# The time mixing's results added by VectorE from PSUM in four of eight groups, and seven places reordered

## The chip, the cores and the metric

One NeuronCore of a Trainium2 chip runs the whole program. The metric is the device time of one execution in microseconds. Engines are called TensorE (PE in the rows), VectorE (DVE), ScalarE (ACT), GpSimd (POOL) and SyncE (SP), whose queue issues nearly all plain DMAs.

## The reference

x is 4 sequences of 1024 tokens of 256 channels in f32. A first layernorm feeds two branches; the output is x + s * silu(f).

```
xn = layernorm(x)
# time mixing
xt = layernorm(xn) * ln_w + ln_b;  x_prev = xt one token earlier
K, V, R = (xt*m + x_prev*(1-m)) @ W  for m, W of k, v, r;  R = sigmoid(R)
S_t = S_(t-1) * sigmoid(time_decay) + K_t
s = xn + (R * (S*exp(time_first) + K) * V) @ Wo.T
# experts: 8 of inner width 128, two per token, chosen within the better of two groups of four
scores = sigmoid(xn @ router);  two experts and their normalized weights w
f = sum over the two of w * (silu(xn @ gate) * (xn @ up)) @ down + the same of a shared expert
```

## The kernel before

The 4096 tokens are 32 tiles of 128 (tokens on partitions) and 8 groups of 512. The order on every engine is written by hand, in one block per engine, and semaphores join them. Products that need more than one pass of TensorE's faster f32 form are split: ScalarE rounds an operand to `hi`, VectorE subtracts it to get `lo`, and `product` (lines 1074 to 1078) adds hi*hi, hi*lo and lo*hi.

**Shared stage.** For each group: VectorE takes statistics (`statistics`, `variance`), GpSimd the power (`root`), VectorE refines it (`first_norm`), ScalarE normalizes the rows in place (`set_xn`), TensorE transposes them (`transposes`), ScalarE and VectorE split them (`t_hi`, `t_lo`), TensorE multiplies by the shared expert (`gate_up`) and the router (`logits`), ScalarE takes silu (`set_silu`) and VectorE h (`set_h`). The logits are copied by ScalarE (`keep_logits`), turned by TensorE (`turn_logits`) and read by VectorE (`read_logits`). `shared_group` on each engine sets the order. The weights of the experts are split on the side (`expert_hi`, `expert_lo`), those of Wo by lines 516 and 907.

**Routing.** VectorE alone (`route`, from line 690) chooses experts and gives every token two places in a sorted list of 71 tiles; mixtures and h of the last groups are placed among its operations.

**Mixing.** For each group g, TensorE (`mix_group`) transposes group g + 1, projects K, then R in two halves with the output products of group g - 1 between them (`y_out`), then V. VectorE mixes (`mixture`), scans K over time (`scan`), multiplies by V and R (`finish_rwkv`, lines 943 and 947) and takes the low half (951). ScalarE rounds, scales, takes the sigmoid (`gate_r`) and copies the outputs out of PSUM (`copy_y`, 586), and GpSimd adds the copy to the rows (`add_y`, 416) between its scatters. It may do that only when the rows of the group have been scattered, unchanged, into `sorted_rows` (64 indirect DMAs, line 429, 8 per group). `sorted_rows` is filled before with padding by one large DMA (301). What VectorE has not done for the weights (`route_rest`) and for experts 6 and 7 stands in group 7.

**Experts.** 71 steps on tiles of the sorted list (`step`); results are scattered to `expert_rows` (441).

**Last stage.** Per group, TensorE sums in PSUM the shared expert's product (`shared_part`, 1320) and the first expert's weighted result (`first_part`, 1324), VectorE adds the second (`gate_sum`, 1032), ScalarE takes silu in place, VectorE multiplies by the row (`gate_product`, 1041), GpSimd adds x, and SyncE stores. `group_banks` says where a group's sums lie; TensorE's waits for `gated_set` keep it off banks still in use:

```
if g < 2:
    return bank[:, GT * g:GT * (g + 1), 0:C]
at_ = 2 * ((g + 2) % 4)
...
pe.wait_ge(gated_set, g // 2 if g < 6 else g - 3)
```

## Time and profile before

| | |
|---|---|
| median of 3 runs | 367.03 us (366.66 to 368.02) |
| the profiled execution | 365.86 us, of which the profile's span is 364.1 us |
| TensorE, VectorE busy | 86%, 76% of the span |
| ScalarE, GpSimd busy | 58%, 53% |
| granted TensorE clock, mean | 0.938 of full |
| DMA | 61.59 MB, mean 169 GB/s |

A line of a timeline has start and duration in us, engine, line of the kernel, operation, the tile written and those read, sizes and the count of merged instructions. In brackets stands how long the engine had been idle before and what released it. An f32 matmul shows as two records. The profiled execution lies 1.17 us under the median.

### The profile page before, as it was taken

What the parts mean: (1) busy time and instruction counts of PE and PEld (TensorE: products, weight loads), DVE (VectorE), ACT (ScalarE), POOL (GpSimd) and SP (SyncE); (2) the same over time, 40 slices, a digit from 0 to 9 for tenths busy, and PEclk for the clock granted to TensorE, in tenths of its full rate; (3) what the DMA queues carried; (4) which work ended last, traced back from release to release, by engine and by line L of the source; (5) the groups of instructions that cost most, each with busy time, mean ns of one, the idle gap of its engine ahead of it and who ended that gap; (6) DMA issues with size and microseconds to landing.
All of it is one profiled execution on the core that took longest, in us unless ns stands there. A gap on an engine that the chain in (4) does not pass through costs nothing.

```text
span 364.1 us, 6438 instructions
## 1 busy us (share of the span) xinstructions
PE 313.9 (86%) x1695; PEld 236.5 (65%) x1695; DVE 275.0 (76%) x721; ACT 212.3 (58%) x514; POOL 192.4 (53%) x198
## 2 busy tenths in 40 slices
PE   5499986974999999999985999999999999759950
PEld 5276664532555556566545899999999998537840
DVE  3858888899988989989894678787777885043890
ACT  2689796817848659657412877777777764011230
POOL 3214164006787876877760466666666667102670
PEclk9689998997899999999996999999999999968995
DMA  7988997002222212112132176777677763599453
GB/s 231 375 361 264 291 294 186 1 0 73 103 72 96 81 61 102 58 66 96 71 101 77 44 206 203 227 233 217 194 234 229 226 203 105 153 391 387 165 171 117
DMA packets 44096, 61.59 MB, mean 169 GB/s; under 512 B 4637, under 2 KB 35232, under 8 KB 43808
## 3 DMA queue, kind: packets, MB, share of 16 engines
q1 hardware_dynamic: 37152, 44.32, 39.4%
q0 software_dynamic: 6480, 16.85, 12.6%
q8 instruction: 16, 0.26, 0.3%
q14 instruction: 16, 0.13, 0.1%
q10 hardware_dynamic: 432, 0.02, 0.1%
HBM read 30.76 MB, written 31.33 MB: 171 GB/s over the span
## 4 chain that ended last, share of the span: by engine, by line
PE 57%; DVE 25%; ACT 5%; issue 5%; DMA 4%; POOL 1%; SPq 0%; ACTq 0%; DVEq 0%; POOLq 0%
PE bank L1169 14%; PE bank L1076 9%; PE bank L1077 9%; PE bank L1078 9%; PE bank L1274 5%; PE bank L1324 4%; PE bank L1320 3%; PE bank L1293 2%; DVE stats L798 2%; DMA wx_lo<-expert_rows 2%; DVE in_lo L840 2%; DMA router_f<-router 2%; DVE wx_lo L832 1%; DVE scratch L947 1%; DVE bank L1032 1%
## 5 line engine op out<-in xcount | busy, mean ns | idle before, releaser
L429 POOL DMA_INDIRECT sorted_rows<-rows,place x64 | 67.8, 1060 | 42.9 <-issue 42.6
L441 POOL DMA_INDIRECT expert_rows<-scratch,dest x71 | 69.9, 985 | 37.7 <-issue 22.3
L1169 PE MATMUL bank<-scratch,wa 128*128 128x512 f32 x96 | 45.8, 622 | 2.9 <-DVE scratch L918 2.6
L1076 PE MATMUL bank<-wx_hi,in_hi 128*128 x142 | 46.2, 325 | 0.3 <-DVE in_lo L998 0.3
L998 DVE TENSOR_TENSOR in_lo<-bank,in_hi 128x256 fp32r<-128x256 f32 x71 | 30.0, 422 | 14.3 <-ACT in_hi L653 12.9
L1078 PE MATMUL bank<-wx_hi,in_lo 128*128 x142 | 40.1, 282 | 0.0
L1077 PE MATMUL bank<-wx_lo,in_hi 128*128 x142 | 40.0, 282 | 0.0
L658 ACT ACTIVATE scratch<-bank 128x128 f32<-128x128 f32 x71 | 19.8, 278 | 23.8 <-PE bank L1078 23.8
L1169 PEld LDWEIGHTS bank<-scratch,wa 128*128 128x128 f32 x96 | 18.4, 200 | 22.6 <-issue 19.6
L1169 PE MATMUL bank<-xring,wa 128*128 128x512 f32 x64 | 29.7, 596 | 2.7 <-ACT scratch L579 1.8
L1004 DVE TENSOR_TENSOR scratch<-bank,scratch 128x128 f32<-128x128 f32 x71 | 20.7, 292 | 13.1 <-ACT scratch L658 6.4
L679 ACT ACTIVATE bank<-bank 128x1024 f32<-128x1024 f32 (+1 forms) x9 | 8.2, 913 | 37.6 <-DVE bank L1032 37.6
L1274 PE MATMUL bank<-ident,xring 128*128 128x128 f32 x142 | 27.6, 276 | 2.2 <-DMA xring<-sorted_rows 1.5
L653 ACT CAST in_hi<-bank 128x256 fp32r<-128x256 f32 x71 | 26.6, 375 | 3.5 <-PE bank L1274 3.5
L575 ACT CAST mid_hi<-scratch 128x512 fp32r<-128x512 f32 x16 | 9.9, 619 | 32.0 <-DVE scratch L947 32.0
L1076 PE MATMUL bank<-wo_hi,mid_hi 128*128 128x256 f32 x64 | 24.6, 384 | 4.3 <-DVE mid_lo L951 4.3
L1076 PEld LDWEIGHTS bank<-wx_hi,in_hi 128*128 128x128 f32 x142 | 26.8, 188 | 1.7 <-issue 0.9
L1077 PEld LDWEIGHTS bank<-wx_lo,in_hi 128*128 128x128 f32 x142 | 26.9, 190 | 0.1
L1078 PEld LDWEIGHTS bank<-wx_hi,in_lo 128*128 128x128 f32 x142 | 26.7, 188 | 0.0
L379 POOL TENSOR_TENSOR rstd<-tmp_a,rstd 128x4 f32<-128x4 f32 x8 | 8.7, 1092 | 33.9 <-DVE tmp_a L821 33.9
L1076 PE MATMUL bank<-wx_hi,mid_hi 128*128 x71 | 26.0, 366 | 0.2 <-DVE mid_lo L1008 0.2
L416 POOL TENSOR_TENSOR rows<-scratch,rows 128x1024 f32<-128x1024 f32 x8 | 17.4, 2180 | 16.0 <-ACT scratch L586 15.9
(185 smaller groups left out, 889.5 us busy)
## 6 DMA issues: line engine op xcount, KB each, us to landing
sorted_rows<-pad_row SPq DMA_DIRECT2D x1, 9159.0 KB, 34.3
xring<-sorted_rows SPq DMA_DIRECT2D x71, 129.0 KB, 2.4
rows<-x SPq DMA_DIRECT2D x8, 512.0 KB, 8.6
wx_lo<-expert_rows SPq DMA_DIRECT2D x4, 1024.0 KB, 12.8
scratch<-expert_w SPq DMA_DIRECT2D x2, 1536.0 KB, 12.2
wx_hi<-expert_rows SPq DMA_DIRECT2D x3, 1024.0 KB, 15.1
scratch<-x SPq DMA_DIRECT2D x5, 512.0 KB
out<-scratch SPq DMA_DIRECT2D x5, 512.0 KB, 2.9
```

The lines of the kernel that those rows point to most:

```text
L416: nc.gpsimd.tensor_tensor(row, y_new.rearrange("p (t c) -> p t c", t=GT), row, ALU.add).then_inc(s_set, 1)
L429: nc.gpsimd.indirect_dma_start(sorted_rows, bass.IndirectOffsetOnAxis(ap=place[:, t:t + 1], axis=0), rows[:, t, :], None).then_inc(scatter ...
L441: nc.gpsimd.indirect_dma_start(expert_rows, bass.IndirectOffsetOnAxis(ap=dest[:, r:r + 1], axis=0), yring[:, r % YRING, :], None, bounds_c ...
L653: nc.scalar.copy(in_hi[:, u % 2, 0:C], bank[:, u % 2, 0:C]).then_inc(e_hi_set, 1)
L658: nc.scalar.activation(silu_t[:, (u - 1) % 2, :], bank[:, 2 + (u - 1) % 2, 0:INNER], ACT.Silu).then_inc(e_silu_set, 1)
L998: nc.vector.tensor_tensor(in_lo[:, u % 2, 0:C], bank[:, u % 2, 0:C], f32(in_hi[:, u % 2, 0:C]), ALU.subtract).then_inc(e_lo_set, 1)
L1004: nc.vector.tensor_tensor(h_t[:, (u - 1) % 2, :], bank[:, 2 + (u - 1) % 2, INNER:2 * INNER], silu_t[:, (u - 1) % 2, :], ALU.mult).then_inc ...
L1076: nc.tensor.matmul(out_ap, hi_l, hi_r, start=first_, stop=False)
L1077: nc.tensor.matmul(out_ap, hi_l, lo_r, start=False, stop=False)
L1078: return nc.tensor.matmul(out_ap, lo_l, hi_r, start=False, stop=last_)
L1169: mm = nc.tensor.matmul(bank[:, bank_no, :], wa[:, w, k, d * P:(d + 1) * P], mixed[:, k * GROUP:(k + 1) * GROUP], start=k == 0, stop=k == ...
L1274: mm = nc.tensor.transpose(bank[:, u % 2, k * P:(k + 1) * P], xring[:, slot, k * P:(k + 1) * P], ident[:])
```

## The change

1. **VectorE adds.** For groups 2 to 5 (`BY_DVE`) VectorE adds the outputs to the rows straight from PSUM (`add_y(g, pair)`, two operations of 128x512, ahead of the finish of the next group). ScalarE's two copies and GpSimd's addition of these groups are gone. Groups 0, 1, 6 and 7 stay as they were.
2. **Plain f32.** The outputs of groups 0 and 7 are products of unsplit f32 operands (`halved`). Group 0's rwkv lies in `tables`, and Wo's f32 stays in `scratch`; so it is loaded late, and SyncE's queue waits for five expert subtractions before it, with the padding DMA behind it. Group 7's second half goes to bank 6.
3. **Silu's table** is loaded at the start, by an activation whose result nobody reads; the last group's silu has a buffer of its own.
4. **Shared stage.** TensorE transposes ahead of turning logits, and group 1 ahead of the first logits; VectorE reads logits behind h; ScalarE spreads the four z tiles over groups 2 to 5.
5. **Its end.** Logits of group 6 are read first, then experts 3 and 4 are subtracted; experts 5 to 7 and Wo go to mixing groups 1 to 4.
6. **Weights.** `choose_scores` stands in groups 5 and 6 and `weights` in group 7.
7. **Last stage.** Groups 1 and 2 get banks of their own beside group 0; VectorE multiplies group 0 before it sums group 1.

```diff
+BY_DVE = range(2, 6)
+def halved(g):
+    return 1 <= g < GROUPS - 1
...
-            if g < 2:
-                return bank[:, GT * g:GT * (g + 1), 0:C]
-            at_ = 2 * ((g + 2) % 4)
+            if g == 0:
+                return bank[:, 0:GT, 0:C]
+            at_ = 2 * ((g + 1) % 4)
...
-            sp.dma_start(wo_stage, wo).then_inc(attn_in, 16)
...
+            sp.wait_ge(experts_lo_set, 5)
+            sp.dma_start(wo_f, wo).then_inc(attn_in, 16)
             sp.wait_ge(pad_set, 3)
             sp.wait_ge(wa_in, 16)
...
-                if g >= ADD_LAG:
+                if g >= ADD_LAG and g - ADD_LAG not in BY_DVE:
                     add_y(g - ADD_LAG)
...
+            nc.scalar.activation(unused[:], vec[:, v_first, :], ACT.Silu)
...
             def gate_r(g, k):
                 act.wait_ge(r_done, 2 * g + k + 1)
+                if g >= 1:
+                    act.wait_ge(rwkv_set, 2 * g - 1 + k)
...
-                if before_:
+                if before_ and g - 1 not in BY_DVE:
                     copy_y(g - 1, 0, g == 1)
...
-                if g >= 1:
-                    read_logits(g - 1)
...
                 set_h(g)
+                if g >= 1:
+                    read_logits(g - 1)
...
-            for e in range(3, 6):
-                expert_lo(e)
-            dve.wait_ge(attn_hi_set, 1)
-            nc.vector.tensor_tensor(wo_lo[:], wo_stage, f32(wo_hi[:]), ALU.subtract).then_inc(attn_lo_set, 1)
             read_logits(GROUPS - 2)
+            expert_lo(3)
+            expert_lo(4)
             read_logits(GROUPS - 1)
...
+            def add_y(g, pair):
+                dve.wait_ge(scattered[g], 16 * TOPK * GT)
+                dve.wait_ge(y_done, 2 * g + pair + 1)
+                first_ = g * GT + 2 * pair
+                row = rows[:, first_:first_ + 2, 0:C]
+                nc.vector.tensor_tensor(row, bank[:, 7 if pair == 0 else 0, :].rearrange("p (t c) -> p t c", c=C), row,
+                                        ALU.add).then_inc(y_added, 1)
...
-                elif g == GROUPS - 1:
-                    expert_lo(6)
-                    expert_lo(7)
-                    route_rest(dve, link)
+                elif g == 1:
+                    dve.wait_ge(attn_hi_set, 1)
+                    nc.vector.tensor_tensor(wo_lo[:], wo_f, f32(wo_hi[:]), ALU.subtract).then_inc(attn_lo_set, 1)
+                elif g <= 4:
+                    expert_lo(g + 3)
+                elif g <= 6:
+                    choose_scores(dve, link, g - 5)
+                else:
+                    weights(dve, link)
+                if g - 1 in BY_DVE:
+                    add_y(g - 1, 0)
+                    add_y(g - 1, 1)
                 finish_rwkv(g)
...
-                turn_logits(g)
                 transposes(g + 2)
+                turn_logits(g)
...
+                            mm = nc.tensor.matmul(there, rwkv_of[g][:, k * GROUP + tok.start:k * GROUP + tok.stop],
+                                                  wo_f[:, k, :], start=k == 0, stop=k == KC - 1)
...
                 if s == 0:
-                    pe.wait_ge(rwhi_set, 2 * GROUPS)
-                    pe.wait_ge(rwlo_set, 2 * GROUPS)
+                    pe.wait_ge(rwkv_set, 2 * GROUPS)
                     y_out(GROUPS - 1, 0)
-                    pe.wait_ge(e_lo_set, 1)
                     y_out(GROUPS - 1, 1)
...
-                if g >= 2:
-                    pe.wait_ge(gated_set, g // 2 if g < 6 else g - 3)
+                if g >= 3:
+                    pe.wait_ge(gated_set, max(1, g - 3))
                 for t in range(GT):
-                    if g >= 2:
+                    if g >= 3 or g >= 1 and t % 2 == 1:
                         shared_part(g, t)
```

How the instructions stand at three places follows; each row is a line of the kernel, an operation, the tile written and those read, the size, and the semaphores it waits for.

VectorE in mixing group 3, from the mixtures of group 4 to the multiplications by V and R; before:

```order
L918 SCALAR_TENSOR_TENSOR scratch<-diagonals,rest,scratch 128x512 [waits k_part_set] x2
L918 SCALAR_TENSOR_TENSOR xring<-diagonals,rest,xring 128x512 [waits r_part_set] x2
L943 TENSOR_TENSOR scratch<-scratch,bank 128x512 [waits v_done,k_read]
L947 TENSOR_TENSOR scratch<-scratch 128x512 [waits r_set,v_read]
L943 TENSOR_TENSOR scratch<-scratch,bank 128x512 [waits v_done,k_read]
L947 TENSOR_TENSOR scratch<-scratch 128x512 [waits r_set,v_read]
```


And after the change:

```order
L950 SCALAR_TENSOR_TENSOR scratch<-diagonals,rest,scratch 128x512 [waits k_part_set] x2
L950 SCALAR_TENSOR_TENSOR xring<-diagonals,rest,xring 128x512 [waits r_part_set] x2
L866 TENSOR_TENSOR wx_lo<-scratch,wx_hi 128x768 [waits experts_hi_set]
L1010 TENSOR_TENSOR rows<-bank,rows 128x2x256 [waits y_done,scattered2] x2
L975 TENSOR_TENSOR scratch<-scratch,bank 128x512 [waits v_done,k_read]
L979 TENSOR_TENSOR scratch<-scratch 128x512 [waits r_set,v_read]
L975 TENSOR_TENSOR scratch<-scratch,bank 128x512 [waits v_done,k_read]
L979 TENSOR_TENSOR scratch<-scratch 128x512 [waits r_set,v_read]
```


An expert subtraction and two additions from PSUM, which wait for the scatters of group 2, now stand ahead of the multiplications.

VectorE at the end of the shared stage, from the last split of the rows to the last reading of logits; before:

```order
L840 TENSOR_TENSOR in_lo<-bank,in_hi 128x1024 [waits thi_set]
L832 TENSOR_TENSOR wx_lo<-scratch,wx_hi 128x768 [waits experts_hi_set] x3
L907 TENSOR_TENSOR wo_lo<-h_all,wo_hi 128x512 [waits attn_hi_set]
L853 COPY tables<-bank 128x32 [waits logit_turned]
L855 TENSOR_TENSOR scratch<-bank,tables 128x8x4 [waits logit_low_set]
L853 COPY tables<-bank 128x32 [waits logit_turned]
L855 TENSOR_TENSOR scratch<-bank,tables 128x8x4 [waits logit_low_set]
```


And after the change:

```order
L874 TENSOR_TENSOR in_lo<-bank,in_hi 128x1024 [waits thi_set]
L887 COPY tables<-bank 128x32 [waits logit_turned]
L889 TENSOR_TENSOR scratch<-bank,tables 128x8x4 [waits logit_low_set]
L866 TENSOR_TENSOR wx_lo<-scratch,wx_hi 128x768 [waits experts_hi_set] x2
L887 COPY tables<-bank 128x32 [waits logit_turned]
L889 TENSOR_TENSOR scratch<-bank,tables 128x8x4 [waits logit_low_set]
```


The first reading moved ahead of the subtractions, of which two are left between the readings.

TensorE in the last stage, from the end of group 0 on (`bank<-shared_down` is the shared expert's part, `bank<-wx` the first expert's); before:

```order
L1324 MATMUL bank<-wx_hi,diagonals 128x256 [waits y_first3]
L1324 MATMUL bank<-wx_lo,diagonals 128x256 [waits y_in1]
L1324 MATMUL bank<-wx_lo,diagonals 128x256 x3
L1320 MATMUL bank<-shared_down,h_all 128x256 [waits gated_set]
L1324 MATMUL bank<-wx_hi,diagonals 128x256 [waits y_in2]
L1320 MATMUL bank<-shared_down,h_all 128x256
```


And after the change:

```order
L1389 MATMUL bank<-wx_hi,diagonals 128x256 [waits y_first3]
L1389 MATMUL bank<-wx_lo,diagonals 128x256 [waits y_in1]
L1385 MATMUL bank<-shared_down,h_all 128x256
L1389 MATMUL bank<-wx_lo,diagonals 128x256 x2
L1385 MATMUL bank<-shared_down,h_all 128x256
L1389 MATMUL bank<-wx_lo,diagonals 128x256
L1389 MATMUL bank<-wx_hi,diagonals 128x256 [waits y_in2]
L1385 MATMUL bank<-shared_down,h_all 128x256
L1389 MATMUL bank<-wx_hi,diagonals 128x256 x2
L1385 MATMUL bank<-shared_down,h_all 128x256
L1389 MATMUL bank<-wx_hi,diagonals 128x256
L1385 MATMUL bank<-shared_down,h_all 128x256 [waits gated_set]
L1389 MATMUL bank<-wx_lo,diagonals 128x256 [waits y_in3]
```


The wait for VectorE's product moved from ahead of group 2 to ahead of group 3, and two shared parts each stand within groups 1 and 2.

## Rows read from the trace of the kernel before

**Rows 1.** The page: busy time, share of the span and instructions, by engine.

```profile
PE 313.9 (86%) x1695; PEld 236.5 (65%) x1695; DVE 275.0 (76%) x721; ACT 212.3 (58%) x514; POOL 192.4 (53%) x198
```

**Rows 2.** Timeline, VectorE, shared stage (start, us, engine, line, operation, count, idle before).

```profile
33.00 0.18 DVE L853 COPY tables<-bank 128x32 f32<-128x32 f32 x1
...
33.32 1.39 DVE L798 BATCH_NORM_STATS2 stats<-rows 128x6 f32<-128x256 f32 x4
...
36.79 0.16 DVE L804 TENSOR_TENSOR tmp_b<-rstd 128x4 f32<-128x4 f32 x1 [0.52 <-POOL rstd L379]
```

**Rows 3.** Timeline, ScalarE, group 0 of the shared stage.

```profile
22.50 1.28 ACT L484 ACT_TABLE_LOAD   x1
```

**Rows 4.** Timeline, VectorE and then TensorE, end of the shared stage.

```profile
55.54 2.77 DVE L832 TENSOR_TENSOR wx_lo<-scratch,wx_hi 128x768 fp32r<-128x768 f32 x3
58.23 0.69 DVE L907 TENSOR_TENSOR wo_lo<-h_all,wo_hi 128x512 fp32r<-128x512 f32 x1
...
59.35 0.58 PE L1126 MATMUL bank<-ident,odd_mix_v 16*128 16x16 f32 x4 [2.57 <-DVE scratch L855]
```

**Rows 5.** Timeline, VectorE, within the routing.

```profile
67.47 0.69 DVE L846 TENSOR_TENSOR h_all<-bank,scratch 128x512 f32<-128x512 f32 x1 [1.08 <-ACT scratch L484]
```

**Rows 6.** Timeline, TensorE, mixing groups 5 to 7.

```profile
158.38 3.60 PE L1169 MATMUL bank<-odd_mix_v,wa 128*128 128x512 f32 x8
...
172.40 3.60 PE L1169 MATMUL bank<-xring,wa 128*128 128x512 f32 x8
175.84 5.31 PE L1169 MATMUL bank<-scratch,wa 128*128 128x512 f32 x12
...
182.41 1.88 PE L1169 MATMUL bank<-scratch,wa 128*128 128x512 f32 x4
```

**Rows 7.** Timeline, GpSimd's addition, VectorE's multiplication beside it, and the next groups' wait.

```profile
104.77 2.19 POOL L416 TENSOR_TENSOR rows<-scratch,rows 128x1024 f32<-128x1024 f32 x1
...
105.67 1.85 DVE L947 TENSOR_TENSOR scratch<-scratch 128x512 f32<-128x512 f32 x1
...
174.39 0.69 DVE L943 TENSOR_TENSOR scratch<-scratch,bank 128x512 f32<-128x512 f32 x1 [1.36 <-PE bank L1169]
```

**Rows 8.** Timeline, ScalarE and then TensorE, mixing group 3.

```profile
126.40 0.58 ACT L579 ACTIVATE scratch<-bank 128x512 f32<-128x512 f32 x1
...
127.15 1.93 PE L1169 MATMUL bank<-scratch,wa 128*128 128x512 f32 x4
```

**Rows 9.** DMA issues (bytes, median us to landing), then GpSimd's 1st and 24th scatter.

```profile
sorted_rows<-pad_row SPq DMA_DIRECT2D x1, 9159.0 KB, 34.3
...
sorted_rows<-rows,place POOLq DMA_INDIRECT x64, 2.6
...
83.63 1.24 POOL L429 DMA_INDIRECT sorted_rows<-rows,place  x1 [24.61 <-issue]
...
116.56 1.02 POOL L429 DMA_INDIRECT sorted_rows<-rows,place  x1 [0.30 <-issue]
```

**Rows 10.** Timeline, VectorE and then TensorE, from the last mixing group to the experts.

```profile
184.33 1.82 DVE L832 TENSOR_TENSOR wx_lo<-scratch,wx_hi 128x768 fp32r<-128x768 f32 x2
...
185.55 3.60 PE L1169 MATMUL bank<-odd_mix_v,wa 128*128 128x512 f32 x8
...
195.43 0.55 PE L1076 MATMUL bank<-wo_hi,mid_hi 128*128 128x256 f32 x1 [4.34 <-DVE mid_lo L951]
...
200.08 0.38 PE L1274 MATMUL bank<-ident,xring 128*128 128x128 f32 x2
```

**Rows 11.** Timeline, TensorE, last stage; then one stretch (clock, DMA share, GB/s).

```profile
321.63 3.78 PE L1324 MATMUL bank<-wx_lo,diagonals 128*128 128x256 f32 x8 [1.92 <-DMA wx_lo<-expert_rows]
328.29 0.70 PE L1320 MATMUL bank<-shared_down,h_all 128*128 128x256 f32 x2 [2.88 <-DVE rows L1041]
...
350.37 0.59 PE L1324 MATMUL bank<-wx_lo,diagonals 128*128 128x256 f32 x2
...
324.00:326.00 2.00, 1.41 (x4) 0.59 (x2) 0.56 (x2) 0.00 (x0) 0.00 (x0) 0.61 1.07 391
```

148 lines of the change are left out of this document (86 added, 62 removed).

## The prediction

> **What bounds the kernel now.** I read the page first, then the chain of waits, then the timelines of the engines stage by stage. TensorE is busy 86% of the span and VectorE 76% [rows 1], an average over four unlike stages. In the shared stage (to about 60 us) VectorE, GpSimd, ScalarE and TensorE hand each group of 512 tokens round in a ring, and VectorE is the slowest link. In the routing (60 to 90 us) VectorE works alone down a serial chain. In the mixing (90 to 189 us) TensorE never stops: V of group 5 starts at 158.38 and V of group 6 at 172.40, a period of 14.02 us [rows 6]. Then TensorE stands still at the seam to the experts and waits 4.34 us for VectorE's low halves [rows 10]. The experts' 107 us are TensorE's and are not edited. In the last stage TensorE waits 2.88 us once for a product of VectorE's and then runs dry of nothing until its end at 350.8 [rows 11]. So I look for what shortens VectorE's chain up to 90 us, for TensorE's work from 90 to 189 us, and for the two waits.
>
> **The parts, in order of time.** Minus is time gained.
>
> *Silu's table, transposes ahead of logits.* The table load of 1.28 us stood between the normalization of group 2 and its silu [rows 3], on the ring. It moves to the start, where ScalarE waits for data. The transposes of group 1 now don't wait for group 0's low halves, so the ring starts earlier too, but x then arrives only so fast. Bounds 0 (DMA sets the start) and -1.3; I take **-1.2**, since the load stood on the ring itself.
>
> *Reading the logits after h.* The pair costs 33.32 - 33.00 = 0.32 us ahead of the statistics [rows 2]. Moved behind h, it lies in the time in which GpSimd takes the root, where VectorE still has 0.52 us idle [rows 2]. Four groups: **-1.3**; bounds 0 and -1.3. ScalarE's z tiles (one per group in place of four at once) go into idle time before its normalization.
>
> *End of the shared stage.* TensorE waits 2.57 us to turn logits, because VectorE first does three expert subtractions (2.77) and wo's (0.61) [rows 4]. Now the logits are read first and only two subtractions stand before the last reading. Then the last turning waits for logits' matmuls and ScalarE's copy of them instead, an estimated 1.75 us after the last split (four matmuls, a copy) where it was 59.35 - 55.54 = 3.8: **-2.1**; bounds -1.0 and -2.6. The subtractions of experts 5 to 7 and wo's go to mixing groups 1 to 4, below.
>
> *Own silu buffer for the last group.* VectorE's idle 1.08 us [rows 5] goes, on the serial chain: **-1.1**; bounds -0.5 and -1.1.
>
> *The padding.* SP's queue now waits for the fifth expert subtraction before wo's load, and the padding DMA stands behind that. The split before those subtractions ends at 55.54 [rows 4], now 2.5 us earlier by the first two terms; with a reading and two subtractions (2.1) and wo's issue the padding is issued at about 55.6. It takes 34.3 us [rows 9]. Before, it was issued as soon as the weights were in and was down long before the first scatter at 83.63, which waited for the places; after the change it lands at 90 to 91, so GpSimd starts its 64 scatters some 7 us later. The 24th scatter came 116.56 - 83.63 = 32.9 us behind the first, with one addition between [rows 9]; the same now gives 123.5, and landed, with 2.6 us [rows 9], 126. The end of the scatters, with only two additions among them, falls at about 181, before V of group 7 ends; what covers it is VectorE's finish of group 7.
>
> *Outputs of groups 0 and 7 in plain f32.* Four f32 matmuls of 512 columns take 175.84 - 172.40 = 3.44 us [rows 6], so one of 256 columns 0.43 and a pair of tiles (four of them) 1.72. The same pair in split halves took 182.41 - (175.84 + 6 x 0.86) = 1.41 [rows 6]. Group 0 pays twice 0.31: **+0.6** on TensorE. In exchange ScalarE's rounding and VectorE's low halves go from both.
>
> *GpSimd's additions.* VectorE's multiplication of two SBUF tensors took 1.85 us beside the addition that started at 104.77, where an operation of the same size takes 0.69 [rows 7]. That made rwkv of group 1 late by 1.15, and ScalarE, whose next blocks stand behind it, late for TensorE. I count **-0.7** for it in group 2, since the addition of group 0 no longer falls there; bounds 0 and -1.15. In later groups TensorE sets the pace anyway.
>
> *VectorE's additions in groups 3 to 6.* Each group gets two operations of the 0.69 form, about 1.3 us, and with them in groups 3 and 4 an expert subtraction (2.77 / 3 = 0.9), in 5 and 6 a product and a sum for the weights (1.1). VectorE's idle time per group is 1.36 us ahead of its finish [rows 7], and some 0.6 within it. Its work, 14.02 less both, is 12.1 us and becomes 14.3 and then 14.5, against a period of 14.02: it falls behind by 0.3 to 0.5 a group, the first 0.6 of it free. How near that is shows in the gate: ScalarE ends it at 126.40 + 0.58 = 126.98 and TensorE's next matmul starts at 127.15 [rows 8], so only 0.2 us of lateness is free, 0.5 with GpSimd's addition gone. Besides, VectorE comes to the first addition at about 125.5 and the scatters of group 2 land at 126. Removed from ScalarE are eight copies, which nobody waited for. Together **+0.7**; bounds 0 and +5 (four groups of 1.25 each, if the operations slow one another).
>
> Two additions stay with GpSimd amid the scatters, and the second (about 124) meets the expert subtraction of group 3. The row shows a stretch of 1.15 us [rows 7], and lateness that the wait for the scatters hides. The Trainium skill (SBUF — State Buffer, "Who interferes with whom") says that a GpSimd operation that starts first holds the shared port to its end and that VectorE, with two inputs in SBUF, is blocked all that time; by that the sum would be about 0.6 us higher at this place. The row fits it: the multiplication ended 0.56 us after the addition did.
>
> *The seam.* V of group 7 ends at 185.55 + 3.44 = 189.0, and the experts' second transposes start at 200.08 [rows 10]: 11.1 us, in which VectorE first ended two expert subtractions (1.82) and the weights, then the finish, then low halves, and TensorE did its outputs at the lower of its two clocks. Now of these VectorE has before V's end only the five small operations, then two products (1.5), then TensorE 2 x 1.72, then a gap of 0.1: 5.1. The wait of 1.5 is shorter than the 2.57 before the turning [rows 4] and the 4.34 here, behind both of which matmuls ran at the lower clock. **-6.0**; bounds -3.5 (scatters or clock late) and -6.2.
>
> *The last stage.* Group 2 now has banks of its own, so its products don't wait for group 0's. TensorE starts group 1 at 321.63 as before, when its rows land [rows 11]. Groups 1 and 2 have 12 records each in line, as the odd tiles' shared part is now done there. At the stretch's clock that is 4.6 us and then 2.6; group 3 starts at 328.8 where it started at 331.9, and the rest needs five times 3.45, so the end is 346.1 in place of 350.8: **-4.7**. Rows of expert results come at 391 GB/s [rows 11], 1 MB each 2.7 us, so group 3's land at 327 and group 7's at 338, ahead of need. Bounds -1.5 (they come later) and -5.
>
> **The sum.** -1.2 - 1.3 - 2.1 - 1.1 + 0.6 - 0.7 + 0.7 - 6.0 - 4.7 = -15.8 us. The profiled execution took 365.86 us (span 364.1): 350.1. The median of the runs shown is 1.2 us above it, 367.03, so I say **351.2**.
>
> **The rivals.**
>
> *The padding rules.* Both gains ahead of 90 us reach the seam only if the sorted rows do. If the padding, or the scatters beside it, last 3 us longer than in these rows, VectorE waits at its first addition and the seam waits for the scatters. For it: a whole queue of 35 us is moved onto a path. Against it: the 34.3 us were measured with inputs still arriving at first. Price 2 to 5: 353 to 356.
>
> *VectorE becomes the bound in the mixing.* 14.5 us of work in 14.02 is close, and where I took 0.7 it is up to 5. Against it: three of the stretched multiplications are gone. Price 2.5: 353.7.
>
> *The last stage is DMA's.* If later rows land 3 us later than 2.7 each gives, TensorE stops for them: 354.4. Against it: the DMA engines are full in that stretch and idle later.
>
> *Slower than before.* The one mechanism that could do it is the padding: from its landing at about 91 on, each us goes whole into the first addition and into the seam. It decides from 18 us on, that is if the padding takes over 52 us instead of 34.3. Then 369 or more. Nothing else uses DMA from 62 to 83 us, so I see no reason.
>
> *The change does not do what it says.* If table loads or readings merely wait elsewhere in the ring, the first terms vanish: 351.2 + 2.5 = 353.7.
>
> **Chances.** Forecast 0.60, padding 0.13, VectorE 0.11, last stage 0.08, ring 0.06, slower 0.01, and 0.01 for no change by several of them at once. A measurement of this kernel tells about 0.5% (1.8 us) from no change. Faster by more 0.97, same 0.02, slower 0.01. The range takes the forecast's bounds and the three rivals above it up to 357; below, the low ends of the uncertain terms give 347.5.
>
> **What would show it.** In the new profile: the last turning of logits at about 54.7 and the scan of group 0 at 77.5; the first scatter at 90 to 91; mixing periods of 14.0 to 14.3 us; two additions of 0.6 to 0.7 us each before VectorE's finish; V of group 7 ending at about 184 and the experts' second transposes 5.1 us behind; TensorE's end 4.7 us nearer to that of the experts. It is wrong if the period is over 14.5, if VectorE waits for scatters by more than 1 us, or if TensorE idles over 1.5 us in the last stage after group 2.

## The result and the profile after

The changed kernel takes 361.71 us (median of 4 runs, 361.31 to 362.87) against 367.27 (366.66 to 368.02): a ratio of 0.9871, with a 95% interval of 0.9846 to 0.9895. It is faster by 1.3% where the prediction had 15.8 us, 4.3%, and the time lies above the range, which ended at 357. The profiled execution took 361.68 us, with a span of 359.9.

Five marks cut the span in stages; they are starts or ends of rows in the timelines of VectorE and TensorE. The difference of two marks does not depend on when the first normalization starts, which moves a whole trace (9.10 to 10.39 us in all traces here). The first row of the table does: it starts at 9.52 here and at 9.97 before.

| from, to | before | after | difference | predicted |
|---|---|---|---|---|
| start to the scan of group 0 | 83.19 | 81.36 | -1.8 | -5.7 |
| to V of group 7 | 102.36 | 110.51 | +8.2 | +0.6 |
| to the experts' second transposes | 14.53 | 8.73 | -5.8 | -6.0 |
| to the first expert's part of group 1 | 121.55 | 121.97 | +0.4 | 0 |
| to TensorE's end | 29.33 | 24.21 | -5.1 | -4.7 |
| to the span's end | 13.14 | 13.12 | 0.0 | 0 |

So the two late terms came out, and the first two rows hold the miss. Of the three signs that the prediction had named for being wrong, one shows: a mixing period over 14.5 us. From the scan of group 2 (106.83) to that of group 3 (129.82) it is 23.0. The busy shares on the page tell nothing of it: TensorE 87%, VectorE 76%, as before [rows 1].

```profile
PE 312.0 (87%) x1679; PEld 234.4 (65%) x1679; DVE 272.6 (76%) x725; ACT 207.0 (57%) x503; POOL 183.7 (51%) x194
```

**The ring of the shared stage.** Rows of the timelines of GpSimd, ScalarE, TensorE and VectorE, in that order:

```profile
29.07 1.04 POOL L421 TENSOR_TENSOR rstd<-tmp_a,rstd 128x4 f32<-128x4 f32 x1
...
31.26 0.51 ACT L527 ACTIVATE diagonals<-rows,rstd 128x256 f32<-128x256 f32 x1 [1.09 <-POOL rstd L425]
31.67 2.06 ACT L497 ACTIVATE rows<-rows,weight,rstd 128x256 f32<-128x256 f32 x4
...
33.88 1.06 PE L1140 MATMUL bank<-ident,rows 128*128 128x128 f32 x8 [1.55 <-ACT rows L497]
...
55.20 1.21 DVE L874 TENSOR_TENSOR in_lo<-bank,in_hi 128x1024 fp32r<-128x1024 f32 x1
...
58.86 0.39 PE L1178 MATMUL bank<-ident,odd_mix_v 16*128 16x16 f32 x4 [0.76 <-ACT odd_mix_v L522]
```

In group 2 ScalarE now comes to the first z tile (L527) ahead of the normalization of group 4 (L497) and waits 1.09 us for the end of GpSimd's second root, whose long step is L421. TensorE's transposes wait for ScalarE in turn. The last split (L874) starts at 55.20 where it stood at 54.40, though the split of group 2 was 2.4 us ahead (23.62 against 26.05). The last turning (L1178) comes at 58.86, where the row of before has 59.35 [rows 4] and the prediction had 54.7; it is 2.45 us behind the end of the last split, where the prediction had 1.75 and before it was 3.8.

**The padding.** Its row of the DMA issues (KB, median us to landing), its issue on SyncE's queue, and then GpSimd's first scatter and its addition of group 0:

```profile
sorted_rows<-pad_row SPq DMA_DIRECT2D x1, 9159.0 KB, 34.5
...
59.74 0.38 SPq L325 DMA_DIRECT2D sorted_rows<-pad_row  x1
...
94.56 1.24 POOL L454 DMA_INDIRECT sorted_rows<-rows,place  x1 [37.38 <-DMA sorted_rows<-pad_row]
...
117.71 2.19 POOL L441 TENSOR_TENSOR rows<-scratch,rows 128x1024 f32<-128x1024 f32 x1
```

It is issued at 59.74, takes as long as before [rows 9], and the first scatter starts at 94.56 instead of 83.63. The addition of group 0 stands behind 16 scatters on GpSimd's queue and starts at 117.71; before, it was 104.77 [rows 7].

**The stop.** ScalarE, VectorE and TensorE around 120 us, then two stretches (us, then busy time with count of TensorE, its weight loads, VectorE, ScalarE, GpSimd; granted clock, DMA share, GB/s):

```profile
119.98 0.58 ACT L616 COPY scratch<-bank 128x512 f32<-128x512 f32 x1 [9.43 <-POOL rows L441]
120.46 0.60 ACT L609 ACTIVATE scratch<-bank 128x512 f32<-128x512 f32 x1
...
121.17 0.69 DVE L979 TENSOR_TENSOR scratch<-scratch 128x512 f32<-128x512 f32 x1 [3.95 <-ACT scratch L609]
...
122.81 1.97 PE L1186 MATMUL bank<-ident,diagonals 128*128 128x128 f32 x8 [6.39 <-ACT scratch L616]
...
110.00:120.00 10.00, 6.42 (x24) 3.32 (x22) 6.39 (x10) 0.57 (x2) 8.35 (x6) 1.00 0.22 79
120.00:130.00 10.00, 7.19 (x18) 4.08 (x19) 3.49 (x6) 7.81 (x15) 7.81 (x8) 0.66 0.24 84
```

This is the place. ScalarE's copy of group 1's output (L616) writes the tile that GpSimd's addition of group 0 (L441) reads, so it waited 9.43 us. Behind it on ScalarE stands the gate of the next half (L609), for which VectorE's second product waits 3.95, and TensorE stands still for 6.39 us. Then it restarts at its lower clock: the eight transposes take 1.97 us and took 1.04 at the higher one, and the stretch from 120 on has a granted clock of 0.66. In the kernel before, the same copy was not held:

```profile
114.04 0.57 ACT L586 COPY scratch<-bank 128x512 f32<-128x512 f32 x1
```

It ran at 114.04, when the addition had ended at 106.96, 7.1 us earlier.

**Additions and seam.** The first pair of VectorE's additions, then TensorE's V of group 7, its outputs and the experts' second transposes:

```profile
137.81 1.27 DVE L1010 TENSOR_TENSOR rows<-bank,rows 128x512 f32<-128x512 f32 x2
...
191.87 3.60 PE L1221 MATMUL bank<-odd_mix_v,wa 128*128 128x512 f32 x8
197.04 3.72 PE L1235 MATMUL bank<-scratch 128*128 128x256 f32 x16 [1.35 <-DVE scratch L979]
...
200.60 0.38 PE L1339 MATMUL bank<-ident,xring 128*128 128x128 f32 x2
```

The additions take 0.64 us each and wait for no scatter. V ends at 195.47, the transposes start 5.13 us later; predicted were 5.1.

**Last stage.** The first expert's part of group 1, and the last record of TensorE:

```profile
322.57 1.22 PE L1389 MATMUL bank<-wx_lo,diagonals 128*128 128x256 f32 x2 [1.77 <-DMA wx_lo<-expert_rows]
...
346.19 0.59 PE L1389 MATMUL bank<-wx_lo,diagonals 128*128 128x256 f32 x2
```

Between them lie 24.2 us, where [rows 11] give 29.3. TensorE waits nowhere in between.

### The profile page after: what moved, and what is told of

The parts are those of the page before. It is cut to its first block, busy times and chain, and to the rows that moved or that the text cites. A ratio compares the mean times of both kernels' runs of the same rounds, so it can differ in the third digit from the quotient of the medians.

```text
span 359.9 us, 6436 instructions
## 1 busy us (share of the span) xinstructions
PE 312.0 (87%) x1679; PEld 234.4 (65%) x1679; DVE 272.6 (76%) x725; ACT 207.0 (57%) x503; POOL 183.7 (51%) x194
## 4 chain that ended last, share of the span: by engine, by line
PE 56%; DMA 14%; DVE 8%; POOL 8%; ACT 6%; issue 5%; SPq 1%; ACTq 0%; POOLq 0%; DVEq 0%
PE bank L1221 11%; DMA sorted_rows<-pad_row 10%; PE bank L1128 9%; PE bank L1130 8%; PE bank L1129 8%; POOL sorted_rows L454 5%; PE bank L1339 5%; PE bank L1389 3%; ACT rows L497 3%; PE bank L1385 3%; PE bank L1358 2%; DMA wx_lo<-expert_rows 2%; PE bank L1140 2%; PE bank L1186 1%; DMA rows<-x 1%
## 5 line engine op out<-in xcount | busy, mean ns | idle before, releaser
L454 POOL DMA_INDIRECT sorted_rows<-rows,place x64 | 68.9, 1077 | 56.3 <-DMA sorted_rows<-pad_row 37.4
L1221 PE MATMUL bank<-scratch,wa 128*128 128x512 f32 x96 | 46.7, 632 | 3.0 <-DVE scratch L950 2.0
L479 POOL TENSOR_TENSOR scratch<-scratch,rows 128x1024 f32<-128x1024 f32 x5 | 10.9, 2175 | 22.6 <-DVE rows L1089 22.6
L1385 PE MATMUL bank<-shared_down,h_all 128*128 128x256 f32 x80 | 21.8, 386 | 0.0
L1221 PEld LDWEIGHTS bank<-xring,wa 128*128 128x128 f32 x64 | 11.6, 190 | 14.7 <-issue 13.6
## 6 DMA issues: line engine op xcount, KB each, us to landing
sorted_rows<-pad_row SPq DMA_DIRECT2D x1, 9159.0 KB, 34.5
wx_hi<-expert_rows SPq DMA_DIRECT2D x3, 1024.0 KB, 14.5
```

The costliest lines, as they stand in the source:

```text
L454: nc.gpsimd.indirect_dma_start(sorted_rows, bass.IndirectOffsetOnAxis(ap=place[:, t:t + 1], axis=0), rows[:, t, :], None).then_inc(scatter ...
L1221: mm = nc.tensor.matmul(bank[:, bank_no, :], wa[:, w, k, d * P:(d + 1) * P], mixed[:, k * GROUP:(k + 1) * GROUP], start=k == 0, stop=k == ...
L1385: nc.tensor.matmul(sum_of(g, t), h_all[:, tile * P:(tile + 1) * P], shared_down[:], start=True, stop=alone)
```

## The experiments

All ratios are to the kernel before, from runs on the same chip. Those of the changed kernel (0.9871), of the first experiment (0.9687) and of the tenth (0.9572) are the bases for the others. By the intervals, a difference of two ratios is uncertain by 0.4 to 0.6 points, 1.5 to 2 us, so what is smaller rests on the rows alone.

**1. Padding early.** SyncE issues the padding as soon as the weights are in; wo is loaded from ScalarE's queue later.

```diff
-            sp.wait_ge(experts_lo_set, 5)
-            sp.dma_start(wo_f, wo).then_inc(attn_in, 16)
...
             nc.scalar.activation(scores, logit, ACT.Sigmoid).then_inc(score_set, 1)
             set_xt(0, 0)
+            act.wait_ge(experts_lo_set, 5)
+            act.dma_start(wo_f, wo).then_inc(attn_in, 16)
...
                             else:
+                                pe.wait_ge(attn_in, 16)
                                 pe.wait_ge(rwkv_set, 2 * g)
...
-            pe.wait_ge(attn_in, 16)
             pe.wait_ge(wa_in, 16)
```

> Theory A (the late padding stops ScalarE: the copy of group 1's output waits for GpSimd's addition of group 0, which stands behind 16 scatters, which wait for the padding): with the padding issued at about 28 us again it is down before the places are ready, the first scatter starts at 82, the addition of group 0 ends at about 105, TensorE has no gap between 117 and 125, V of group 7 ends at about 187.5 in place of 195.5, and the time is 353.7 (352.5 to 355), 2.2% below the changed kernel. Theory B (the loss in the mixing is VectorE's new work or the clock, not the padding): the mixing stays as long, 360.5 to 362. Theory C (some of the 8 us comes back as waits of VectorE for scatters or of the experts for sorted rows): 355 to 359.

Measured: 355.37 us, ratio 0.9687 (0.9638 to 0.9736). Rows of GpSimd, VectorE, ScalarE and TensorE:

```profile
82.04 1.24 POOL L451 DMA_INDIRECT sorted_rows<-rows,place  x1 [24.62 <-issue]
...
103.12 2.19 POOL L438 TENSOR_TENSOR rows<-scratch,rows 128x1024 f32<-128x1024 f32 x1
...
103.05 2.83 DVE L978 TENSOR_TENSOR scratch<-scratch 128x512 f32<-128x512 f32 x1
...
113.71 0.58 ACT L615 COPY scratch<-bank 128x512 f32<-128x512 f32 x1
...
112.74 1.96 PE L1220 MATMUL bank<-xring,wa 128*128 128x512 f32 x4 [1.35 <-ACT scratch L608]
119.39 1.04 PE L1185 MATMUL bank<-ident,diagonals 128*128 128x128 f32 x8
```

The 6.39 us are gone; from the scan of group 0 to V of group 7 it is 103.97 us instead of 110.51. That is 6.5 us, and the runs give 1.9%, 6.7 us. The waits are those of theory A. The time lies 0.4 us above its range, in that of theory C, and V of group 7 ends at 189.2 in place of 187.5, but not by the waits of theory C: no wait for scatters or sorted rows shows. The rows show the next loss: GpSimd's addition of group 0 now meets VectorE's product of two SBUF tensors, which takes 2.83 us instead of 0.69 and ends 0.57 after the addition. TensorE waits 1.35 us behind it.

**2. Padding late in the kernel before.**

```diff
             sp.wait_ge(wa_in, 16)
+            sp.wait_ge(experts_lo_set, 5)
             sp.dma_start(sorted_rows.rearrange("(i p) c -> p i c", p=P),
```

> The kernel before, with the padding alone held until the fifth expert subtraction (issued at about 58 in place of 28 us). Theory A: landing at about 92.5, the addition of group 0 ends at 117 to 118, the copy of group 1, which ran at 114.04, waits about 4 us, a second wait of 1 to 2 us follows at the addition of group 1, and some is lost to the lower clock behind it: +4 to +8 us, 371 to 375. Theory B: 367, no change, since the scatters have time until the end of the mixing.

Measured: 369.88 us, ratio 1.0075 (1.0037 to 1.0113). GpSimd's first scatter and addition, then TensorE in the mixing and at the seam:

```profile
91.64 1.41 POOL L430 DMA_INDIRECT sorted_rows<-rows,place  x1 [33.31 <-DMA sorted_rows<-pad_row]
...
114.10 2.20 POOL L417 TENSOR_TENSOR rows<-scratch,rows 128x1024 f32<-128x1024 f32 x1
...
119.22 1.09 PE L1135 MATMUL bank<-ident,diagonals 128*128 128x128 f32 x8 [1.00 <-ACT scratch L587]
...
195.29 0.69 PE L1275 MATMUL bank<-ident,xring 128*128 128x128 f32 x2 [5.02 <-DMA xring<-sorted_rows]
...
203.80 0.38 PE L1275 MATMUL bank<-ident,xring 128*128 128x128 f32 x2
```

The lateness alone makes the kernel before slower, by 0.8% (2.7 us) in the runs and 4.0 us in the profiled spans (368.1 against 364.1): the sign of theory A, but in the runs below its low end of 4. The wait in the mixing is small here, 1.00 us, as the addition ended at 116.30. More is lost at the seam, where TensorE waits 5.02 us for sorted rows: 17.1 us from V of group 7 in place of 14.5. Theory B is out, and the price of a late padding depends on what stands behind the scatters. The late additions also fall on other work of VectorE: its copy of 128x2 after the scan of group 3, which takes 0.2 us elsewhere, takes 2.75 beside the addition of group 1.

**3 and 4. Two orders of the ring undone**, on top of the first: the z tiles of group 0 together ahead of group 7's normalization, and TensorE's turning ahead of the transposes.

```diff
-                if g >= 2:
-                    set_z_tile(0, g - 2)
+                if g == GROUPS - 3:
+                    set_z(0)
...
-                transposes(g + 2)
                 turn_logits(g)
+                transposes(g + 2)
```

> As the first run (padding early), and the four z tiles of group 0 together ahead of the normalization of group 7 again, in place of one in each ring group from the third on. Theory A (the first z tile makes ScalarE wait at 28 to 32 us for GpSimd's second root, and that stop costs the ring what its earlier start gave): the third split of the ring is not delayed, the last split of the ring ends 1 to 1.5 us earlier and the time is 0.5 to 1.5 us below the first run. Theory B (the ring is bound elsewhere after 30 us and the stop is made good): within 0.3 us of the first run. Rival C: four tiles together (1.7 us) ahead of group 7 cost as much as they free: +0.5.

Measured: 355.14 us, 0.9680 (0.9631 to 0.9728), no difference from the first. ScalarE, then TensorE:

```profile
47.98 1.70 ACT L524 ACTIVATE diagonals<-rows,rstd 128x256 f32<-128x256 f32 x4
...
51.80 1.06 PE L1139 MATMUL bank<-ident,rows 128*128 128x128 f32 x8 [1.56 <-ACT rows L494]
```

The split of group 6 starts at 46.79 instead of 49.39, so the ring did gain 2.6 us. The four tiles then stand ahead of the last normalization, TensorE waits 1.56 us for it, and soon after runs at the lower clock (granted 0.50 from 55 to 57 us, where the first experiment has 1.00): both kernels scan group 0 within 0.2 us. So the stop of theory A is there, its gain in time is not, and what happens is rival C's.

> As the first run, with TensorE turning the logits of a group ahead of the transposes two groups on, as in the kernel before (VectorE still reads them after h). Theory A (in the changed order ScalarE waits at keeping the logits, 0.83 to 0.88 us a group, for logits that come behind transposes and turning): ring period back from 6.1 to 5.8 us and 1 to 1.5 us less. Theory B (the turning waits for the kept logits and would hold the transposes, which gate the ring): 0 to +1.5 us.

Measured: 362.44 us, 0.9885 (0.9837 to 0.9933), 7 us slower. The splits come 7 to 8 us apart (25.62, 32.62, 40.53, 48.40, 56.28). Both theories were far off. The turning waits until the logits before it are read, and these are now read behind h, so it holds the transposes behind it on TensorE. VectorE's reading and TensorE's turning behind it show it in the third of these periods:

```profile
37.74 0.19 DVE L888 TENSOR_TENSOR scratch<-bank,tables 128x32 f32<-128x32 f32 x1
...
38.03 0.39 PE L1177 MATMUL bank<-ident,odd_mix_v 16*128 16x16 f32 x4 [1.22 <-issue]
```

The transposes start at 38.35, though ScalarE had normalized their rows by 36.03. The last experiment, in which both are moved together and the period is 5.8, agrees.

**5. z tiles where ScalarE waits anyway**, behind its copy of the transposes.

```diff
-                if g >= 2:
-                    set_z_tile(0, g - 2)
                 set_xn(g + 2)
...
                 t_hi(g + 2)
+                if g >= 2:
+                    set_z_tile(0, g - 2)
                 keep_logits(g + 1)
```

> As the first run (padding early), with ScalarE's z tiles of group 0 still one a group, but behind the copy of the transposes instead of ahead of the normalization, where ScalarE waits 0.8 to 1.3 us for the logits anyway. Theory A (the two costs of the z tiles are the stop for the second root in group 2 and, when put together, 1.7 us ahead of group 7): split of group 6 at about 46.8 as in the third run and of group 7 at 52.7, routing 1.5 to 2.5 us earlier, time 1.5 to 2.5 us below the first run (about 353). Theory B (the ring's end is held by the logits' chain, whatever the splits do): the splits come earlier and the first sigmoid does not; within 0.5 us.

Measured: 352.19 us, 0.9594 (0.9563 to 0.9625), 1.0% below the first. ScalarE, then VectorE's splits:

```profile
34.99 0.51 ACT L524 ACTIVATE diagonals<-rows,rstd 128x256 f32<-128x256 f32 x1
35.91 0.58 ACT L519 COPY odd_mix_v<-bank 16x512 f32<-16x512 f32 x1 [0.42 <-PE bank L1167]
...
35.26 1.22 DVE L873 TENSOR_TENSOR in_lo<-bank,in_hi 128x1024 fp32r<-128x1024 f32 x1
...
52.54 1.21 DVE L873 TENSOR_TENSOR in_lo<-bank,in_hi 128x1024 fp32r<-128x1024 f32 x1
```

The tile fits into the wait for the logits and leaves 0.42 us of it. The ring's period is 5.5 us, below the 5.8 of before, and group 0 is scanned at 78.69, 2.9 us earlier than in the first. Theory A holds, with a little more than its 1.5 to 2.5 us in this trace. (Group 0 is scanned at 78.6 to 80.2 in all kernels with this edit, and at 80.7 to 81.9 with the padding early and the tiles where the change has them.)

**6 and 7. Who adds**, on top of the first: VectorE for groups 0 to 5, or GpSimd for all.

```diff
-BY_DVE = range(2, 6)
+BY_DVE = range(0, 6)
...
-BY_DVE = range(2, 6)
+BY_DVE = range(0)
```

> As the first run, with VectorE also making the additions of groups 0 and 1 (all but the last two). Theory A (GpSimd's addition of group 0 at 103.12 to 105.31 holds VectorE's multiplication, 2.83 us in place of 0.69, and that is on TensorE's path): the multiplication takes 0.69, the scan of group 2 starts about 2 us earlier, time 1.5 to 2.2 us below the first run. Theory B (the two additions of 0.69 in group 1 take up what the multiplication frees, since VectorE has only 1.3 us idle there): within 0.5 us.

Measured: 353.32 us, 0.9639 (0.9609 to 0.9669), 0.5% below the first. VectorE's additions of group 0 and the product behind them:

```profile
99.69 1.28 DVE L1009 TENSOR_TENSOR rows<-bank,rows 128x512 f32<-128x512 f32 x2
...
101.82 0.69 DVE L978 TENSOR_TENSOR scratch<-scratch 128x512 f32<-128x512 f32 x1
```

The product takes 0.69 us again, and from the scan of group 0 to V of group 7 it is 101.98 us, 2.0 less. Theory A holds by the rows; the difference to the first lies within the uncertainty of the runs, but against the next experiment, on the same chip, it is 2.4 us.

> As the first run, with GpSimd making all eight additions, and ScalarE the copies, as in the kernel before. Theory A (VectorE's additions cost some 1 us over groups 3 to 7, periods of 14.12 to 14.41 against 14.02 before, and GpSimd's cost nothing but its own time): 0.5 to 1 us less than the first run. Rival B (GpSimd's additions stretch VectorE's multiplications by 0.5 to 2 us each and push the scatters 2.2 us later apiece, so that the experts' first rows are awaited at the seam): 1 to 4 us more.

Measured: 355.74 us, 0.9694 (0.9668 to 0.9720): no difference from the first. The mixing is 0.3 us shorter, of which groups 3 to 7 make 0.7 (56.24 against 56.97 us from the scan of group 3 to that of group 7), and the scatters end at 185.7 in place of 174.8 and cost nothing. Rival B's 1 to 4 us are out. Theory A's 0.5 to 1 us is too small for the runs to tell from nothing. So for groups 2 to 5, the subject of the change, who adds makes no difference that the runs can show.

**8. Last stage as before**, on top of the first.

```diff
-            if g == 0:
-                return bank[:, 0:GT, 0:C]
-            at_ = 2 * ((g + 1) % 4)
+            if g < 2:
+                return bank[:, GT * g:GT * (g + 1), 0:C]
+            at_ = 2 * ((g + 2) % 4)
```

> As the first run, with the last stage as in the kernel before (banks of group 2 shared with group 0, shared part of group 1 alone done ahead, the old waits and order of sums). Theory A (the banks of its own are worth what the traces give from the start of group 1 to TensorE's end, 29.3 against 24.2 us): 4 to 5.2 us more than the first run, and TensorE stops 2.5 to 3 us after group 1 for a product of VectorE's. Theory B (the DMA that brings the rows sets the end): under 2 us more.

Measured: 361.11 us, 0.9830 (0.9799 to 0.9861), 1.5% or 5.2 us more. TensorE:

```profile
316.89 3.78 PE L1386 MATMUL bank<-wx_lo,diagonals 128*128 128x256 f32 x8 [2.65 <-DMA wx_lo<-expert_rows]
323.56 1.22 PE L1382 MATMUL bank<-shared_down,h_all 128*128 128x256 f32 x2 [2.88 <-DVE rows L1088]
```

The wait of 2.88 us for VectorE's product is back, and from group 1 to TensorE's end it is 30.7 us against 25.3. Theory A holds.

**9. The late padding without the shared tile.** On the changed kernel, the copy of group 1's output goes to a tile of its own.

```diff
+        y_of = [y_new, tables[:].rearrange("p a n -> p (a n)")] + [y_new] * (GROUPS - 2)
...
-                if pair == 0 and not first_:
+                if pair == 0 and g >= 6:
                     act.wait_ge(s_set, by_pool(g))
...
             dve.wait_ge(y_done, 2)
+            dve.wait_ge(s_set, 2)
```

> The changed kernel with its late padding kept, and one thing changed: ScalarE's copy of group 1's output goes to a tile of its own (the tables, free from the end of group 0's output to group 5), so that it does not wait for GpSimd's addition of group 0. Theory A (the late padding costs its time through that one wait, not through the scatters or DMA traffic): the first scatter still starts at 94 to 95 and the addition of group 0 still ends at 120, but TensorE has no gap between 117 and 125, and 4.5 to 6.5 us of the 6.7 come back: 355.5 to 357.5. Theory B (the late scatters cost it elsewhere as well: VectorE's first addition waits for the scatters of group 2, or the seam for the sorted rows): a gap of 3 us or more moves to VectorE's addition of group 2 or to the seam, 358.5 to 361.5.

Measured: 358.11 us, 0.9777 (0.9741 to 0.9814). GpSimd, VectorE and TensorE:

```profile
117.95 2.19 POOL L442 TENSOR_TENSOR rows<-scratch,rows 128x1024 f32<-128x1024 f32 x1
...
117.51 3.19 DVE L981 TENSOR_TENSOR scratch<-scratch 128x512 f32<-128x512 f32 x1
...
133.60 1.29 DVE L1012 TENSOR_TENSOR rows<-bank,rows 128x512 f32<-128x512 f32 x2 [2.64 <-DMA sorted_rows<-rows,place]
...
126.14 1.96 PE L1223 MATMUL bank<-scratch,wa 128*128 128x512 f32 x4 [2.02 <-ACT scratch L610]
134.99 1.06 PE L1188 MATMUL bank<-ident,diagonals 128*128 128x128 f32 x8 [2.03 <-issue]
```

The scan of group 3 comes at 123.32 instead of 129.82, so the stop was the copy's wait, all of it. But then VectorE waits 2.64 us for the scatters of group 2 at its first addition, and at V of group 7 2.3 of the 6.5 are lost again. 3.4 us remain in the runs, between the two ranges. Both theories hold in part: the late scatters are awaited at two places, one behind the other.

**10 to 13. The three edits together, and three parts of the change undone on top of them.** Undone are, in the eleventh, the early place of VectorE's work (experts 6 and 7, scores, weights, all in group 7 again); in the twelfth, group 7's f32 output; in the thirteenth, ScalarE's early silu.

```diff
-                elif g <= 4:
-                    expert_lo(g + 3)
-                elif g <= 6:
-                    choose_scores(dve, link, g - 5)
-                else:
-                    weights(dve, link)
+                elif g == 2:
+                    expert_lo(5)
+                elif g == 7:
+                    expert_lo(6)
+                    expert_lo(7)
+                    choose_scores(dve, link, 0)
+                    choose_scores(dve, link, 1)
+                    weights(dve, link)
...
-    return 1 <= g < GROUPS - 1
+    return 1 <= g
...
-            nc.scalar.activation(unused[:], vec[:, v_first, :], ACT.Silu)
```

> The changed kernel with the three edits that gained: padding early (first run), z tiles behind the copy of the transposes (fifth), VectorE's additions for groups 0 and 1 too (sixth). If their gains lie one behind another on the path, they add: 355.1 - 2.9 - 1.9 = 350.3 (349.5 to 351.2). If two of them hide each other: 351.5 to 352.3.

Measured: 350.67 us, 0.9572 (0.9540 to 0.9605), within what adding gives.

> As the kernel with the three edits, but with VectorE's subtractions of experts 6 and 7, both choices of scores and the weights all in group 7, ahead of its finish, as in the kernel before. Theory A (what shortened the seam is in part that VectorE comes to V of group 7 in time): its 1.9 + 2.2 us stand ahead of the finish, V of group 7 is read late, and the span from V of group 7 to the experts' second transposes is 8.73 + 2 to 3.5; time 1.5 to 3.5 us more, less up to 0.6 that groups 3 to 6 give back. Theory B (only the f32 output counts): under 0.7 more.

Measured: 353.94 us, 0.9659 (0.9627 to 0.9691). TensorE ahead of the outputs of group 7:

```profile
187.56 5.15 PE L1236 MATMUL bank<-scratch 128*128 128x256 f32 x16 [4.07 <-DVE scratch L978]
```

The seam is 12.9 us instead of 8.73, and the mixing 0.7 shorter: 0.9% or 3.3 us more in the runs.

> As the kernel with the three edits, but with group 7's output in split halves again (ScalarE's rounding and VectorE's low halves ahead of its products). Theory A (these two steps stood on the path of the seam, 0.62 and 2 x 0.73 us behind the last product, and the halved outputs are 0.62 us shorter than the f32 ones at full clock): the span from V of group 7 to the experts' second transposes is 8.73 + 1 to 2, time 1 to 2 us more. Theory B (TensorE's clock and the transposes set the seam): no more than 0.5.

Measured: 352.90 us, 0.9630 (0.9599 to 0.9662), the same place:

```profile
187.29 0.36 PE L1128 MATMUL bank<-wo_hi,mid_hi 128*128 128x256 f32 x1 [2.82 <-DVE mid_lo L983]
```

The seam is 11.1 us, and the runs have 0.6% or 2.2 us more, a little over theory A. The two parts together (4.2 and 2.4 us in the rows, 3.3 and 2.2 in the runs) account for the seam's gain of 5.8.

> As the kernel with the three edits, without ScalarE's early silu, so that the table load of 1.28 us falls ahead of group 0's silu again. Theory A (it stood on the ring, as the prediction took it): every split from the second on 1 to 1.3 us later, time 1 to 1.3 us more. Theory B (the arrival of x and TensorE's first matmuls set the start, the load hides): within 0.3 us.

Measured: 349.93 us, 0.9537 (0.9511 to 0.9563), not slower, and the lowest of all. ScalarE:

```profile
20.85 1.28 ACT L506 ACT_TABLE_LOAD   x1
...
23.71 1.01 ACT L500 CAST in_hi<-bank 128x1024 fp32r<-128x1024 f32 x1 [0.24 <-PE bank L1137]
```

The load now stands where ScalarE otherwise waits 0.95 us for TensorE. The copy of group 2's transposes starts 6.32 us after that of group 1. In the kernels with the early load, early padding and the z tiles at the same place it is 5.7 (last) to 6.4 us (tenth), so the rows show no cost of the load, and the runs show none. Theory B holds.

**14. z tiles moved, padding late.** The changed kernel with the diff of the fifth alone.

> The changed kernel with its late padding kept and the z tiles behind the copy of the transposes. Theory A (the two losses are independent: the ring issues the padding earlier, the stop stays as long): splits as in the fifth run, routing and padding 2.5 to 3 us earlier, TensorE's gap at group 2 stays 6 to 6.5 us, time 2.4 to 3 us below the changed kernel, 358.8. Theory B (with the ring as short as predicted the late padding costs little, as the prediction had it): 353 to 355.

Measured: 362.15 us, 0.9851 (0.9812 to 0.9889), no different from the changed kernel. GpSimd, then TensorE:

```profile
92.97 1.24 POOL L454 DMA_INDIRECT sorted_rows<-rows,place  x1 [38.00 <-DMA sorted_rows<-pad_row]
...
121.62 1.97 PE L1186 MATMUL bank<-ident,diagonals 128*128 128x128 f32 x8 [7.65 <-ACT scratch L616]
```

Group 0 is scanned 2.6 us earlier, at 78.73, and the padding is issued at 57.13. The padding takes 1 us longer here (35.5 against 34.5), so the first scatter is only 1.6 us earlier and the addition of group 0 1.2 us (116.52). TensorE waits 7.65 us instead of 6.39, and V of group 7 starts 1.2 us earlier. Both theories are wrong: with the padding late, the mixing hangs on the scatters and more than half of the ring's gain is waited away; the runs show nothing of the rest. The two losses are not independent.

**15. Reading ahead of h again**, and the turning ahead of the transposes, on the three edits.

```diff
             def shared_group(g):
+                if g >= 1:
+                    read_logits(g - 1)
...
                 set_h(g)
-                if g >= 1:
-                    read_logits(g - 1)
...
-                transposes(g + 2)
                 turn_logits(g)
+                transposes(g + 2)
```

> As the kernel with the three edits, with VectorE reading a group's logits ahead of the statistics again, and TensorE turning them ahead of the transposes, both as in the kernel before. Theory A (the reading's 0.32 us is on the ring's path and that alone): ring period 5.8 in place of 5.5 us, time 1.2 to 1.6 us more. Theory B (ScalarE's copies of logits and z tiles are what paces the ring now): within 0.5 us. Rival C (as in the fourth run the turning holds the transposes): 3 us or more.

Measured: 351.50 us, 0.9582 (0.9556 to 0.9608), 0.1% above the tenth, within the intervals. The period is 5.8 instead of 5.5, but the last split starts at 52.46, where the fifth has 52.54: the last group gives it back. In the fifth the next-to-last period is 6.1 and the last 5.6, here 6.4 and 4.5. Theory B holds, by another way than it says.

## Why the prediction was wrong

**The step that failed first is the padding.** It named the row and the landing, and had it land at 90 to 91. The first scatter came at 94.56, mostly because the ring was late: the last split ended at 56.41, not at 53.0. But it looked only at two waiters, VectorE's first addition and the end of the scatters. GpSimd's addition of group 0 also stands behind 16 of them, and ScalarE's copy of group 1 waits for that addition. The two additions that stay with GpSimd were placed late (the second at about 124) and priced as contention, never as a link. Even a landing at 90.5 would have brought the stop: with [rows 9] the addition would start some 21 us behind the first scatter and end at 114, and the copies were by the same forecast due 5.7 us ahead of 114.04. Cost: 6.5 to 6.7 us (first experiment). The stop itself is the copy's wait (ninth experiment), and with that wait gone a second one for the scatters takes part of its place. The rival of the padding rules had a price of 2 to 5 and the wrong waiter.

**The ring's terms failed second.** Silu's table was taken at -1.2, with the load on the ring (it stood ahead of group 0's silu, not of group 2's); with the load back at its place the runs are no slower (0.9537 against 0.9572, thirteenth experiment). The ring does start earlier, but by its order: from the first normalization to the split of group 1 it is 8.99 us in the changed kernel and the same without the early load (thirteenth), against 10.57 before. The prediction names the earlier transposes of group 1 in this term and took x for their limit; which part of the new order at the start gives the 1.6 us was not tried apart. Reading behind h shortens the period by the 0.3 us predicted, but the last group gives it back (last experiment). The z tiles were said to go into idle time; ahead of the normalization they did not, and cost 2.9 us (fifth experiment; the runs have 0.9%, 3.4 us). From the last split to the first step of the routing it is 1.5 us less than before (5.0 against 6.5), where the term for the stage's end had -2.1; the wait for the last turning was sized too small. With the tiles moved, the scan comes at 78.69, 4.5 us earlier than before, against the 5.7 predicted.

**Right in mechanism, and near in size:** the silu buffer (from the first step of the routing to the scan 1.15 us less, predicted 1.1); the additions of VectorE (groups 3 to 7 together 1.0 us longer in the first experiment, and periods of 14.1 to 14.4, predicted 14.0 to 14.3); the seam (-5.8, predicted -6.0), of which VectorE's earlier work makes more than the f32 output; the last stage (-5.1, predicted -4.7).

**GpSimd's additions** were put at -0.7. In the changed kernel the addition of group 0 meets no product, as the stop holds that. With the padding early it stretches the product by 2.1 us, and without it the mixing is 2.0 us shorter (sixth experiment). Before, the stretch was 1.2 us, so the term had the wrong sign once the padding is early: the addition of group 0 falls on a product again, and holds it for longer than before [rows 7]. The prediction also had TensorE never stop in the mixing; before, it waits 0.22 us at 98.02 and 0.77 at 113.05 for the gate, the second behind the held product.

In sum, with three of its places mended the kernel has 0.9572 of the time before, 350.67 us on its chip; the change as it stands has 0.9871. That the first comes near the forecast's 15.8 us is luck and no support for its sum: there the ring gives less than was summed for it, and VectorE adds for six groups, not four.

## What to carry to other kernels

When a transfer is issued later, follow each queue behind it to its end and list every engine that waits there, also through a tile that is shared with a later group; the waiter that decides need not be the one that uses the data. Work that is "moved into idle time" has to stand where the engine idles, not ahead of the link for which others wait, and nothing that it waits for may be late itself. A gain upstream of a fixed wait is worth nothing, so mend in that order: here the ring's 2.9 us counted with the padding early, and with it late no more than 1.2 us of it reached V of group 7.

## What the hardware showed

A GpSimd addition of two SBUF tensors held VectorE's product of two SBUF tensors of 128x512 to its own end in each of the 38 meetings in the traces of this case: the product ended 0.54 to 0.57 us behind the addition, and took 0.94 to 3.19 us instead of 0.69, by how early in the addition it came. The product by V, one of whose operands is in PSUM, kept its 0.69 us within the same additions (at 104.95 in the kernel before). The Trainium skill (SBUF — State Buffer, "Who interferes with whom") says that the one that issues first keeps the shared port and the other is blocked for all that time. The length of the hold agrees. The order of issue cannot be confirmed by these records: in the ninth experiment the product's record starts at 117.51, 0.44 us ahead of the addition's, and it was still held until 120.70. GpSimd's times are rough in such a trace, but at 0.69 us the product would have ended 1.9 us before the addition.

The padding of 9.2 MB took 33.9 to 37.3 us when issued at 26 to 28 us, amid the loads of the weights (13 traces), and 34.5 to 35.5 us when issued at 57 to 60 us, with at most wo's 256 KB loaded beside it (4 traces). The first eight scatters behind a late padding came 1.50 us apart in the changed kernel, and 1.31 in the kernel before; what stretched them was not tried.
